# Attention layer: the next batch's queries made inside group 1's octets, code without a batch loop, one setup stage

### Which function is being tuned?

```python
q = conv1x1(x, wq)                                   # 128 x 4096 queries per batch
off = conv(q.reshape(B * 2, 64, H, W), w_dw, stride 4, 5x5, depthwise)      # 16 x 16 positions
off = gelu(off / sqrt(var(off, channels) + EPS) * ln_w)
off = w_off @ off                                    # two offsets and a gate per position
pos = tanh(off[:, 0:2]) / 16 + reference_points
xs = grid_sample(x, pos) * sigmoid(off[:, 2])        # 256 sampled keys
k, v = conv1x1(xs, wk), conv1x1(xs, wv)
bias = grid_sample(rpe, (queries - pos) * 0.5)       # 4096 x 256 per head
out = softmax(q k * scale + bias) v
return conv1x1(out, wo)                              # added to the layer's input
```

### What was edited?

Setup: masks, statistics, weight loads and preparation share one stage, with the images on SyncE's queue and the weights on ScalarE's; batch 0 stays in the place where it is normalised. The negation of the table `rpe` comes at the start of the layer's block. Batches: the loop over them is written out, and the waits that needed a register are plain. Inside the 16 half steps of group 1, GpSimd normalises the next batch, TensorE projects it and transposes its first half, ScalarE copies the results; the new queries go to `q_next` (the memory of `rows_T`), from where transfers bring them to `q`. The convolution's 25 taps are shared by VectorE (8), GpSimd (7) and TensorE (10) and stand in the last half steps and the drain. The second half of the transposes follows the offsets' projection.

```diff
-CONV_BY_DVE = [(2, 2), (2, 3)] + [(y, x) for y in range(3) for x in range(5) if (y, x) not in ((2, 2), (2, 3), (2, 4))] + [(3, 0)]
-CONV_BY_PE = [(2, 4)] + [(y, x) for y in range(4, 2, -1) for x in range(4, -1, -1) if (y, x) != (3, 0)]
+CONV_BY_DVE = [(2, 2), (2, 3), (0, 4)] + [(1, x) for x in range(5)]
+CONV_BY_POOL = [(3, 2), (3, 3), (3, 4)] + [(0, x) for x in range(4)]
+CONV_BY_PE = [(2, 4)] + [(4, x) for x in range(5)] + [(3, 0), (3, 1), (2, 0), (2, 1)]
...
+            images = [xn, *(room[:, k * HW:(k + 1) * HW] for k in range(4)), q[:, :],
+                      rows_T[:, :, :, :].rearrange("c a k n -> c (a k n)"), probs[:, :, :, :].rearrange("c a j n -> c (a j n)")]
...
+                for b in range(B):
+                    sp.dma_start(images[b], x_in[b]).then_inc(image_loaded[b], 16)
...
+                for b in range(B - 3):
+                    take_stats(b)
+                dve.wait_ge(masks_made, 1)
                 dve.wait_ge(loaded, 16 * LOADS)
...
-        def batches(eng, body):
-            with eng.Fori(0, B) as b:
+        def batches(body):
+            for b in range(B):
                 body(b)
...
+        def side_bank(n):
+
+            return bank[mix_bank] if n % 2 else bank[out_bank]
+
+        Q_STEP = [k + 4 for k in range(CHUNKS)]
+        XT_STEP = [12, 13, 14, 16]
+        LATE_BANK = {4: 0, 5: 1, 6: 5, 7: 7}
...
+            def move_q(b, k):
+
+                if b:
+                    sp.wait_ge(l_in_psum, octet(b - 1, 1, k) * 4 + 4)
+                wait_q(sp, b, k)
+                sp.dma_start(q[:, queries(k)], q_next[:, queries(k)]).then_inc(q_moved, 16)
...
+                for n in range(HALVES):
+                    scale(1, n // 2, n % 2)
+                    if b + 1 < B:
+                        if n == 1:
+                            normalise(0)
+                            normalise(1)
+                        if 2 <= n < CHUNKS:
+                            normalise(n)
+                        if 11 <= n < 15:
+                            pool_tap(b + 1, n - 11)
+                if b + 1 < B:
+                    for n in range(4, len(CONV_BY_POOL)):
+                        pool_tap(b + 1, n)
...
                     for n in range(HALVES + 2):
+                        if ahead and n in Q_STEP:
+                            if n % 2 and n >= 7:
+                                pe.wait_ge(acc_done, octet(b, 1, (n - 7) // 2) + 2)
+                            if n % 2 == 0 and n >= 6:
+                                pe.wait_ge(o_copied, octet(b, 1, (n - 6) // 2) + 2)
+                            project_q(b + 1, Q_STEP.index(n), side_bank(n))
+                        if ahead and n in XT_STEP:
...
+                            turn_x(b + 1, XT_STEP.index(n), side_bank(n))
                         if n + 1 < HALVES:
                             logits(g, (n + 1) // 2, (n + 1) % 2)
+                        if ahead and n in Q_STEP:
+                            wait_q(pe, b + 1, Q_STEP.index(n))
+                        if ahead and n in XT_STEP:
+                            pe.wait_ge(xT_by_act, (b + 1) * CHUNKS + XT_STEP.index(n) + 1)
                         if n >= 4 and n % 2 == 0:
                             attend(g, (n - 4) // 2)
                         if n >= 2:
                             turn(g, (n - 2) // 2, n % 2)
+                        if ahead and n == HALVES - 1:
+                            pe.wait_ge(added, octet(b, 1, OCTS - 1) * 4 + 6)
+                            conv_taps(range(0, 1))
+                        if ahead and n == HALVES:
+                            conv_taps(range(1, 3))
+                        if ahead and n == HALVES + 1:
+                            conv_taps(range(3, 6))
...
                 attend(1, mix_last)
+                if b + 1 < B:
+                    conv_taps(range(6, 8))
                 mix(1, mix_last)
+                if b + 1 < B:
+                    conv_taps(range(8, len(CONV_BY_PE)))
...
                     for m in range(4 * half, 4 * half + 4):
+                        if m % 4 == 2 and g == 1 and b + 1 < B:
+                            if n in Q_STEP:
+                                copy_q(b + 1, Q_STEP.index(n), side_bank(n))
+                            if n in XT_STEP:
+                                copy_x(b + 1, XT_STEP.index(n), side_bank(n))
...
+                        if g == 1 and b + 1 < B and n >= HALVES:
+                            if n == HALVES:
+                                wait_q(dve, b + 1, CHUNKS - 1)
+                            conv_taps(b + 1, range(2 * (n - HALVES), 2 * (n - HALVES) + 2))
```

More of the change, by code:

```diff
@@ L103, in __init__, with group_scales @@
         self.shift = mem.sbuf("shift", [C, B])
[L106 to L149, removed]
+def group_scales(nc, sh, layer, stat_ps=None):
     with ExitStack() as ctx:
@@ L289, in layer0 @@
         spare = probsT[:, 1, :, :, :, :].rearrange("c t h k n -> c (t h k n)").rearrange("c (k n) -> c k n", n=KEYS)
-        off, cen, gel, xs = (spare[:, k, :] for k in range(4))
+        xs = spare[:, 3, :]
+        behind = hats[:, :, :].rearrange("c s n -> c (s n)")[:, HW:HW + 4 * KEYS].rearrange("c (k n) -> c k n", n=KEYS)
+        off, cen, gel, tap_product = (behind[:, k, :] for k in range(4))
+        q_next = rows_T[:, :, :, :].rearrange("c a k n -> c (a k n)")
         xs_T = probs[:, 1, 0:2, :].rearrange("c j n -> c (j n)")
@@ L306, in layer0 @@
         one = table[:, T_ONE:T_MEAN]
+        rpe_loaded = mem.sem("rpe_loaded")
+        rpe_ready = mem.sem("rpe_ready")
         with ExitStack() as sctx:
@@ L315, in layer0 @@
             spread = smem.sem("spread")
+            image_loaded = [smem.sem(f"image_loaded{b}") for b in range(B)]
             spare_wo = xraw[:, 4 * C:6 * C].rearrange("c (g n) -> c g n", g=GROUPS)
-            LOADS = 5 + GROUPS * 5 + ROW_PAIRS * STRIPS
+            room = bias[:, :, :].rearrange("c u n -> c (u n)")
+            images = [xn, *(room[:, k * HW:(k + 1) * HW] for k in range(4)), q[:, :],
+                      rows_T[:, :, :, :].rearrange("c a k n -> c (a k n)"), probs[:, :, :, :].rearrange("c a j n -> c (a j n)")]
+            LOADS = 5 + GROUPS * 5
             block = sctx.enter_context(nc.Block())
@@ L322, in _ @@
             def _(sp):
+                for b in range(B):
+                    sp.dma_start(images[b], x_in[b]).then_inc(image_loaded[b], 16)
+            @block.gpsimd
+            def _(pool):
+                pool.memset(rpe[:, :, :, RPE:C], 0.0).then_inc(zeroed, 1)
+                pool.memset(sh.ident[:, :], 0.0).then_inc(masks_begun, 1)
+                pool.memset(sh.group_mean[:, :], 1.0 / GROUP).then_inc(masks_begun, 1)
+                pool.wait_ge(masks_begun, 2)
+                pool.affine_select(out=sh.ident[:, :], in_=sh.ident[:, :], compare_op=ALU.not_equal, fill=1.0,
+                                   base=0, pattern=[[-1, C]], channel_multiplier=1).then_inc(masks_made, 1)
+                pool.affine_select(out=sh.group_mean[:, :], in_=sh.group_mean[:, :], compare_op=ALU.is_ge, fill=0.0,
+                                   base=0, pattern=[[-GROUP, C // GROUP], [0, GROUP]], channel_multiplier=1).then_inc(masks_begun, 1)
+                pool.wait_ge(masks_begun, 3)
+                pool.affine_select(out=sh.group_mean[:, :], in_=sh.group_mean[:, :], compare_op=ALU.is_ge, fill=0.0,
+                                   base=GROUP - 1, pattern=[[GROUP, C // GROUP], [0, GROUP]], channel_multiplier=-1)
@@ L323, in _ @@
+            @block.scalar
+            def _(act):
                 for k, name in enumerate(("wq", "wk", "wv", "wo")):
-                    sp.dma_start(raw[:, k, :], w[name]).then_inc(loaded, 16)
-                sp.dma_start(table[:, :], table_in).then_inc(loaded, 16)
+                    act.dma_start(raw[:, k, :], w[name]).then_inc(loaded, 16)
+                act.dma_start(table[:, :], table_in).then_inc(loaded, 16)
                 for g in range(GROUPS):
                     rows = slice(GC * g, GC * (g + 1))
-                    sp.dma_start(wdw[rows, :], w["w_dw"]).then_inc(loaded, 16)
-                    sp.dma_start(lnw[rows, :], col(w["ln_w"])).then_inc(loaded, 16)
+                    act.dma_start(wdw[rows, :], w["w_dw"]).then_inc(loaded, 16)
+                    act.dma_start(lnw[rows, :], col(w["ln_w"])).then_inc(loaded, 16)
@@ L330, in _ @@
                     for k in range(3):
-                        sp.dma_start(offc[rows, k:k + 1], col(w["w_off"][k])).then_inc(loaded, 16)
-                sp.wait_ge(zeroed, 1)
+                        act.dma_start(offc[rows, k:k + 1], col(w["w_off"][k])).then_inc(loaded, 16)
+                act.wait_ge(zeroed, 1)
                 for pair in range(ROW_PAIRS):
@@ L354, in _, with take_stats @@
             def _(dve):
+                def take_stats(b):
+                    dve.wait_ge(image_loaded[b], 16)
+                    for j in range(CHUNKS):
```

(174 more changed lines are left out.)

79 lines of the change are left out of this document (35 added, 44 removed).

### What did one profiled run look like?

One profiled execution on the slowest core, in us unless ns is written; L12 is line 12 of the kernel. 1 busy time (PEld: TensorE's weight loads), 2 busy tenths in 40 slices (PEclk: granted clock), 3 DMA queues, 4 the chain that ended last, 5 costly groups with the idle time before them and its releaser, 6 DMA issues. The chain is left out here.

```text
span 5471.7 us, 121942 instructions
## 1 busy us (share of the span) xinstructions
PE 4530.7 (83%) x43590; PEld 3483.6 (64%) x43590; DVE 3905.6 (71%) x7821; ACT 3288.7 (60%) x5832; POOL 2936.6 (54%) x2155
## 2 busy tenths in 40 slices
PE   2898989897979797942674586999997999999996
PEld 1666666565656565621332244777776999999996
DVE  4777777676767777767987948999984556656664
ACT  1766667676767676742443445666654777777774
POOL 0646455464646454542643437888882444444474
PEclk9898989898988888965887797999998999999998
DMA  4000000000000000023453331110103000000367
GB/s 157 17 33 17 33 17 29 21 25 25 21 29 17 18 33 17 18 68 99 146 158 106 122 98 40 37 54 35 55 25 144 0 0 0 0 0 0 31 54 161
DMA packets 354862, 268.55 MB, mean 49 GB/s; under 512 B 285104, under 2 KB 286384, under 8 KB 348272
## 3 DMA queue, kind: packets, MB, share of 16 engines
q1 hardware_dynamic: 351440, 258.00, 16.5%
q10 hardware_dynamic: 2976, 4.59, 0.2%
HBM read 156.27 MB, written 67.11 MB: 41 GB/s over the span
## 5 line engine op out<-in xcount | busy, mean ns | idle before, releaser
L528 POOL TENSOR_TENSOR l_probs<-l_probs,l_inv 128x1024 f32<-128x1024 f32 x256 | 497.1, 1947 | 563.2 <-DVE l_inv L951 562.4
L2010 POOL TENSOR_TENSOR l_sum<-l_sum,l_prod 128x1024 f32<-128x1024 f32 x224 | 538.6, 2405 | 111.9 <-ACT l_prod L2107 93.7
L2190 DVE SCALAR_TENSOR_TENSOR l_acc<-l_xpad,l_w,l_acc 128x1024 f32<-128x1024 f32 x448 | 574.5, 1289 | 14.8 <-ACT l_acc L2091 1.3
L607 PEld LDWEIGHTS l_upper<-l_rows_T,l_hats 128*64 128x64 f32 x16384 | 510.7, 140 | 88.0 <-issue 86.2
L784 ACT ACTIVATE l_probs<-l_probs,l_shift 128x256 f32<-128x256 f32 x1024 | 506.6, 496 | 82.0 <-DVE l_shift L936 81.2
L607 PE MATMUL l_upper<-l_rows_T,l_hats 128*64 128x64 f32 x16384 | 545.9, 226 | 0.0
L518 POOL TENSOR_TENSOR l_hats<-l_table,l_place 128x1024 f32<-128x1024 f32 x256 | 514.7, 2010 | 0.0
L514 POOL TENSOR_TENSOR l_hats<-l_table,l_place 128x256 f32<-128x256 f32 x256 | 217.5, 850 | 546.1 <-DVE l_place L888 373.7
L918 DVE COPY l_rows_T<-l_lower 128x1024 f32<-128x1024 f32 x256 | 313.3, 1224 | 178.9 <-PE l_lower L591 178.9
L591 PE MATMUL l_lower<-l_hats,l_rpe 32*128 32x256 f32 x4096 | 308.4, 417 | 130.0 <-DVE l_hats L912 69.4
L936 DVE CUSTOM_DVE_ANT_0 l_probs<-l_lower,l_bias 128x256 f32<-128x256 f32 x1024 | 370.0, 418 | 46.9 <-PE l_lower L622 29.1
(11 more groups left out here) (331 smaller groups left out, 11447.7 us busy)
## 6 DMA issues: line engine op xcount, KB each, us to landing
stat_xs<-in_x SPq DMA_DIRECT2D x8, 2048.0 KB, 23.4
l_hats<-in_x SPq DMA_DIRECT2D x8, 2048.0 KB, 8.7
l_xraw<-in_x SPq DMA_DIRECT2D x8, 2048.0 KB, 8.7
after_layer<-l_xraw SPq DMA_DIRECT2D x64, 256.0 KB, 2.0
l_xblk<-after_layer SPq DMA_DIRECT2D x32, 512.0 KB, 5.0
l_xsum<-after_layer SPq DMA_DIRECT2D x32, 512.0 KB, 5.6
l_xres<-after_layer SPq DMA_DIRECT2D x32, 512.0 KB, 3.8
after_layer<-l_res SPq DMA_DIRECT2D x32, 512.0 KB, 3.9
```

Of the source, the lines that this page charges most:

```text
L528: pool.tensor_tensor(part, part, inv[:, u, cols].rearrange("c (j o) -> c j o", o=1).to_broadcast([C, 4, KEYS]), ALU.mult).then_inc(scaled_ ...
L607: last = pe.matmul(bank[4 + half][64 * s:64 * s + 64, n * UNITS:(n + 1) * UNITS], xhat(g, ky)[:, k * W:(k + 1) * W], rows_T[:, ky % 2, k, ...
L2010: pool.tensor_tensor(part33(blk), part33(blk), rows(prod33[:, j % PRODUCTS, :]), ALU.add).then_inc(added33, 1)
L2190: last = dve.scalar_tensor_tensor(acc, src, tap, acc, op0=ALU.mult, op1=ALU.add)
```

### How long did it take before?

| | |
|---|---|
| time, median of 3 (lowest to highest) | 5471.83 us (5464.58 to 5474.8) |
| the profiled execution's own time | 5473.44 us |
| its span | 5471.7 us |
| granted TensorE clock, mean | 0.902 |
| busy PE, PEld, DVE, ACT, POOL | 4530.7, 3483.6, 3905.6, 3288.7, 2936.6 us |

### What was predicted before the run?

TensorE, busy 65.53 of 71.40 us, was taken to bound group 1's octets. Setup 36 us plus seven turns of net 5 us (35) made 71, about 64 trusted: 5408 us, between 5350 and 5450 in 8 cases of 10.

### What happened to the run time?

Change in run time: -1.2%.

| | before | after |
|---|---|---|
| time, median (lowest to highest) | 5468.2 us (5458.95 to 5474.8) | 5401.91 us (5400.39 to 5407.65) |
| the profiled execution's span | 5471.7 us | 5405.8 us |
| granted TensorE clock, mean | 0.902 | 0.908 |
| busy PE, DVE, ACT, POOL | 4530.7, 3905.6, 3288.7, 2936.6 us | 4489.4, 3886.9, 3253.4, 3097.3 us |

The changed kernel is faster by 66 us; the ratio is 0.9882 (95% interval 0.9864 to 0.9899).

The account below looks back on a forecast made before the run.

Parts of the forecast that it names:

- 36 us from the setup: Setup ahead of the first layer: loads and preparation run beside the statistics, saving 36 us, once.
- the forecast's 62: Setup: the first normalisation was to start near 62 us instead of 98.58.
- 24 us of prelude: Each turn between batches: 24 us from last accumulation to mean, afterwards about 2.5 us of additions.
- 5 us of stretch in the drain, from TensorE's taps: Drain of the last octets: TensorE's ten taps (9.08 us) stand there and stretch it by 5 us per turn.
- 12 us for the work inserted in the octets: Group 1's octets: projections and transposes add some 9 us, with waits for ScalarE's copies about 12 us per turn.
- twelve steps: Inserted work on TensorE: it waits some 0.3 us twelve times for ScalarE's copy of each result.
- 71 in the sum: Whole change: setup and seven turns together 71 us, of which about 64 was trusted.
- 7 us off for GpSimd's part in the octets: Whole sum: 71 us trusted only to about 64, since GpSimd's taps and normalisation may hold up its scaling.

### Why was the prediction right in its total, and wrong in two parts?

It forecast 5408 us; the kernel takes 5401.91. The measured cause has three parts. The new setup stage, run alone, gains 24 us. The straight code, run alone, gains 10 us (6 to 17). What is left, 66 - 24 - 10 = about 32 us by the medians and 26 by the ratios, is put down to the next batch's preparation being moved into the octets. The traces say the same in another way: 283.19 us from mean to mean with the straight code alone and 279.77 with all of the change, 3.4 us in each of seven turns or 24 us. No run had that part alone, so it is a difference and not a measurement of its own.

- *36 us from the setup.* This step failed by size: 29.4 us at the first normalisation (98.58 to 69.17), 25.3 at the mean of the convolved queries behind it, 24 in the runs of the setup alone. The step let the weight loads run beside the statistics at no cost. Beside 16.8 MB of images the small loads, which took 2.3 us from issue to landing before, took 36.4, and VectorE, whose queue has the weights' preparation behind the fifth image, stood 11.75 us. With all statistics ahead of the preparation the normalisation started at 62.07, the forecast's 62. GpSimd's share of the first convolution, which the step did not count, cost 4 us more.
- *24 us of prelude (normalising, projecting and convolving between two batches), of which 2.5 remain.* Right in size: from the last accumulation to the mean 24.61 us became 3.00. Not all of it went by the moved work, as the point on the straight code says.
- *5 us of stretch in the drain, from TensorE's taps.* The drain, from the last octet's first addition to the last accumulation, grew by 7.2 us (14.25 to 21.48), and the reason was half of it. Leaving out eight of TensorE's ten taps moved the drain only to 20.56 us, leaving out six of VectorE's eight only to 21.26, and both together to 17.40: two queues were filled to about the same length. Some 2 of the 7.2 us are not taps at all: two of the four sets of transposes stand in the drain, with 0.53 us of matmuls each and waits of 0.27 and 0.75 us for ScalarE's copies (an estimate from the timeline). The taps' own stretch is then near the forecast's 5.
- *12 us for the work inserted in the octets.* The octets grew by 7.6 us (46.17 to 53.76); with the 2 us of transposes in the drain some 9.7 us answer to the term. It was too dear by its waits, which were put at 0.3 us for each of twelve steps: TensorE stood 0.71 us, and once 1.14, for a copy of ScalarE, but these waits mostly took the place of others, and an octet with two projections grew by 1.93 us, of which their matmuls are 1.72.
- *The straight code* stood in no term of the sum; what it gives lay inside the 24 us of prelude, which the forecast put down to the moved work alone. This is the second failed step: the loop's end cost every turn. Before, ScalarE stood 2.27 us in "issue" (idle with nothing shown that it waited for) ahead of the next batch and then loaded a table for 1.28 us, and TensorE's first projection began 2.34 us behind the accumulation that freed it; with the loop written out alone the idle time and the load were gone from that place, the projection began after 0.05 us, and a turn was 3.1 us shorter in the trace. The Trainium skill, on the page "Runtime: NRT & Kernel Launch", section "Instruction fetch mechanics", says that a taken branch out of the fetched window must fetch its target page before execution goes on. This case's traces agree: at each of the seven turns one transfer of 0.01 MB on an instruction queue starts inside those 2.2 to 2.3 us, and with the straight code five of the seven turns have none in the 4 us ahead of the normalisation. For which engine the transfers came, the traces do not say.

So the setup gave some 11 us less than forecast, and the seven turns some 10 us more (45.5 by the trace, against 35), since octets and drain took back 14.8 us of each and not 17. These errors cancelled, 70.8 us at the last mean against 71 in the sum, and that is luck. So is the rest: the forecast took 7 us off for GpSimd's part in the octets, and the runs came out at 66 us, but the cost of GpSimd that the traces show, 4 us in the first prelude, is already in the 70.8.

### What carries over to other kernels?

Work that is moved into a stage whose binding engine is nearly full costs there what its instructions last on that engine, and gains only what it leaves empty elsewhere: here 21.6 us left the turn and 15 us came back. Ask of every queue what stands behind the inserted work, since two queues filled to the same length hide each other, and emptying one alone shows nothing. A loop's end is a term of its own, read from the "issue" idle and the table load at the first instruction of each round, and work that waits for small loads under way beside large ones belongs behind the work that does not: that order alone started the first normalisation 7.1 us earlier here.

### What did the runs show of the hardware?

- Transfers of 0.2 KB on ScalarE's queue took 36.4 us to land while 16.8 MB of images were under way on SyncE's queue, and 2.3 us without them, on SyncE's queue. Both times they stood behind the same 457 KB of weights; beside the images the 16 transfer engines were 90% busy or more from 5 to 47 us.
- GpSimd's multiplication by a tap, 225 to 256 elements at a stride of four, took 1.15 us in the median, and its normalisation of 512 elements in a row 0.77 us.
- With eight of TensorE's ten taps left out, the mean of the convolved queries started 0.9 us earlier behind the last octet's first addition (in the turn near 936 us), but its two matmuls then took 1.19 us instead of 0.67: the granted clock was 0.50 there (the lower level, 1.2 GHz) instead of 1.00, after TensorE had stood 3.12 and 2.57 us. The next two matmuls paid the same again, which took back what that drain had won. In the changed kernel itself the mean takes 1.19 us at four of the seven turns; with the taps left out it does at all six that lack them.
- A table load of ScalarE took 1.28 us, and the kernel with the batch loop has one ahead of the normalisation in each of its eight rounds, the straight code none.
